# Conditioning layer on one core: one trace sum and two small operations to VectorE, the mask's cast to ScalarE

**Profile.** The page is one execution under the profiler, slowest core; times in us unless marked ns, Lnnn a source line. Parts: engine busy times, 40 slices in busy tenths (PEclk is TensorE's granted clock), DMA queues, the critical chain, the costliest instruction groups (busy, mean ns, idle before and its releaser), DMA issues. The chain is left out here.

```text
span 1126.3 us, 15057 instructions
## 1 busy us (share of the span) xinstructions
PE 939.8 (83%) x4616; PEld 676.5 (60%) x4616; DVE 743.0 (66%) x1523; ACT 470.3 (42%) x843; POOL 663.5 (59%) x495
## 2 busy tenths in 40 slices
PE   5981399999999999988478899998777798999960
PEld 3761289998999899973134555554454465556540
DVE  3547366766676667534578999999874786777620
ACT  2331055445544555354346665666422132233320
POOL 1113415545554555325899999999850577777870
PEclk9885599999999999998689999999876999999995
DMA  2559514444443443223212652344348599997558
GB/s 78 149 185 368 157 47 90 94 117 86 89 96 77 120 90 52 29 57 108 86 51 75 214 159 87 111 136 119 104 140 317 172 254 254 270 260 152 94 72 157
DMA packets 90455, 151.28 MB, mean 134 GB/s; under 512 B 15816, under 2 KB 72848, under 8 KB 87248
## 3 DMA queue, kind: packets, MB, share of 16 engines
q1 hardware_dynamic: 55184, 95.46, 25.9%
q0 software_dynamic: 25104, 39.86, 20.5%
q10 hardware_dynamic: 10096, 15.10, 4.1%
HBM read 115.37 MB, written 43.42 MB: 141 GB/s over the span
## 5 line engine op out<-in xcount | busy, mean ns | idle before, releaser
L628 POOL TENSOR_TENSOR wide<-wide 128x1024 f32<-128x1024 f32 x64 | 156.5, 2459 | 32.1 <-issue 32.1
L1239 DVE TENSOR_TENSOR_SCAN wide<-bank,wide 128x512 f32<-128x512 f32 x128 | 149.4, 1209 | 21.8 <-POOL wide L628 21.8
L855 ACT ACTIVATE h_raw<-bank,b 128x512 f32<-128x512 f32 x128 | 87.9, 688 | 168.3 <-PE bank L1602 165.9
L1194 DVE TENSOR_TENSOR h_lo<-h_raw,h_hi 128x512 fp32r<-128x512 f32 x128 | 87.2, 692 | 93.9 <-ACT h_hi L859 93.9
L1617 PE MATMUL bank<-w_hi,h_hi 128*128 128x256 f32 x512 | 144.3, 282 | 0.1
L1617 PE MATMUL bank<-w_lo,h_hi 128*128 128x256 f32 x512 | 142.1, 277 | 0.0
L1617 PE MATMUL bank<-w_hi,h_lo 128*128 128x256 f32 x512 | 142.0, 277 | 0.0
L602 POOL DMA_INDIRECT x_rows<-ob,put x64 | 110.9, 1733 | 27.3 <-issue 14.3
L636 POOL TENSOR_TENSOR wide<-wide 128x1024 f32<-128x1024 f32 x46 | 108.5, 2358 | 11.9 <-issue 8.2
L879 ACT ACTIVATE wide<-wide,blend 128x512 f32<-128x512 f32 x128 | 84.1, 716 | 59.9 <-POOL wide L628 56.5
L1602 PE MATMUL bank<-ex_hi,w_hi 128*128 128x512 f32 x256 | 100.3, 392 | 4.9 <-issue 4.9
(11 more groups left out here) (230 smaller groups left out, 2034.1 us busy)
## 6 DMA issues: line engine op xcount, KB each, us to landing
wide<-in_mwp SPq DMA_DIRECT2D x40, 512.0 KB, 4.4
wide<-m_rows SPq DMA_DIRECT2D x16, 1024.0 KB, 4.8
w1s<-in_fW SPq DMA_DIRECT2D x8, 1024.0 KB, 5.0
w2s<-in_fW SPq DMA_DIRECT2D x8, 1024.0 KB, 5.3
own<-in_mwp SPq DMA_DIRECT2D x15, 512.0 KB, 4.2
z_rows<-zrow SPq DMA_DIRECT2D x8, 640.0 KB, 7.1
head<-in_mwp SPq DMA_DIRECT2D x9, 512.0 KB, 4.4
xt<-in_x SPq DMA_DIRECT2D x8, 512.0 KB, 3.9
```

Source lines behind the costliest of these rows:

```text
L628: G.tensor_tensor(drive[n % DRIVES], gb[d % 2], md[d // HD][:, d % HD, :].unsqueeze(1).to_broadcast([P, CT, S]), ALU.mult).then_inc(c_u, 1)
L855: A.activation(h1_raw[f % 4][:, :], bank[:, 2 + f % 4, :], ACT.Gelu_apprx_tanh, bias=b1_0[:, bass.ds(e, 1), f]).then_inc(b_h, 1)
L1194: V.tensor_tensor(h1_lo[:, f, :], h1_raw[f % 4][:, :], h1_hi[:, f, :].bitcast(F32), ALU.subtract).then_inc(b_lo, 1)
L1239: o = V.tensor_tensor_scan(dst[:, c, :], decay[:, d:d + 1].to_broadcast([P, S]), drive[(D * b + d) % DRIVES][:, c, :], 0.0, ALU.mult, ALU.add)
```

**Starting point.**

- median of 3 runs: 1133.94 us (1129.67 to 1136.48)
- profiled execution, own time: 1128.04 us
- its span: 1126.3 us
- VectorE busy: 743.0 us, 66% of the span
- GpSimd busy: 663.5 us, 59%
- ScalarE busy: 470.3 us, 42%
- GpSimd products, L628: 64 x 2459 ns
- GpSimd sums, L636: 46 x 2358 ns

**Computes.**

```python
ctx = causal_ema(x, tau_ctx)
wg = sigmoid(concat([x, ctx]) @ Wg.T + bg);  gated = x * wg
mod = 0.5 + sigmoid(gelu(x @ Wn1.T + bn1) @ Wn2.T + bn2)          # 8 values per token
traces = vmap(lambda tau, m: causal_ema(gated * m[..., None], tau))(tau_raws, mod)   # 8 traces
temporal = einsum('dbtc,dc->btc', traces, softmax(blend, axis=0))  # weighted sum of the 8
out = (gelu(x @ Wsoma.T + bsoma) * sigmoid(temporal @ Wtemp.T + btemp)) @ Wout.T
z = (out - mean(out)) / sqrt(var(out) + 1e-05) * gamma + beta
# then: logits = z @ router_w.T, the best 8 of 64 experts, at most 128 tokens per expert
```

**Change tried.** The third sum of each batch moves from GpSimd to VectorE, where it stands directly ahead of the fourth. The two tiny operations on mean and variance move from the head of `rstd_of` (GpSimd) to the end of `stats` (VectorE). The mask's copy to bf16 moves from VectorE's `pick` to ScalarE, behind `exponentials`, for all batches but the last; VectorE's `route_weights`, which overwrites the mask, waits for it.

```diff
@@ GpSimd
             def rstd_of(q):
                 pool.wait_ge(c_mv, level(q))
                 pool.wait_ge(c_no, level(q - 1, TT))
-                G.tensor_scalar(veps1[:, :], mv1[:, :, 1], 4 * EPS, None, ALU.add)
-                G.tensor_scalar(shift1[:, :], mv1[:, :, 0], -1.0, None, ALU.mult)
-                pool.drain()
                 G.tensor_tensor(rstd1[:, :], veps1[:, :], mhalf[:, :], ALU.pow)
...
                 if on(b):
                     add_trace(b, 2)
-                if on(b):
-                    add_trace(b, 3)
@@ ScalarE
+            def mask_out(q):
+                act.wait_ge(c_top, level(q))
+                A.activation(mask_all[:, :, q * TT:(q + 1) * TT].rearrange("p e t -> p t e"), mask[:, :, :], ACT.Copy).then_inc(c_ma, 1)
...
                     exponentials(b - 2)
+                    mask_out(b - 2)
@@ VectorE
                 for j in range(TT):
                     V.bn_aggr(mv1[:, j, :], stat1[:, j, :])
-                dve.drain().then_inc(c_mv, 1)
+                dve.drain()
+                V.tensor_scalar(veps1[:, :], mv1[:, :, 1], 4 * EPS, None, ALU.add)
+                V.tensor_scalar(shift1[:, :], mv1[:, :, 0], -1.0, None, ALU.mult).then_inc(c_mv, 1)
...
                 V.tensor_tensor(mask[:, :, :], rep[:, :, :], lgp, ALU.not_equal).then_inc(c_top, 1)
                 dve.drain()
-                V.tensor_copy(mask_all[:, :, q * TT:(q + 1) * TT].rearrange("p e t -> p t e"), mask[:, :, :])
                 if q == B - 1:
+                    V.tensor_copy(mask_all[:, :, q * TT:(q + 1) * TT].rearrange("p e t -> p t e"), mask[:, :, :])
                     dve.drain()
+                    dve.wait_ge(c_ma, level(B - 2))
...
             def route_weights(q):
                 dve.wait_ge(c_ex, level(q))
+                if q < B - 1:
+                    dve.wait_ge(c_ma, level(q))
...
                 if on(b - 1):
                     stats(b - 1)
                 if on(b):
+                    add_trace(b, 3)
                     add_trace(b, 4)
```

**Predicted.** GpSimd and VectorE were both taken as full where the change acts, GpSimd alone as the limit in the first two steps. From 1134 us, 4 us gained there and 2 us lost over six steady steps gave 1132 us, range 1121 to 1145.

**After the run.** The edit cost 0.77% of the run time.

The changed kernel took 1142.27 us (median of 10 runs, 1138.36 to 1145.08); the kernel before, in the runs beside it, 1133.64 us (10 runs, 1125.73 to 1139.50). The ratio is 1.0077, 95% interval 1.0055 to 1.0100: slower by 0.8%, 8.6 us between the medians.

A forecast was written before the change was run, and what follows sets the result against it.

The forecast's parts named there:

- how often the product slips in: Between VectorE's back-to-back third and fourth sums: a GpSimd operation can start there; neither always nor never was assumed, 37.8 us a step.
- the middle: Steady step between 36.8 us and 38.7 us: 37.8 us taken as likely, six such steps costing about 2 us.
- the wait: VectorE's third sum meeting a running GpSimd product, the two taking turns: about 1.9 us more, a step of 38.7 us.
- a steady step without the wait: VectorE's step when no sum meets a product: 37.46 - 0.82 - 1.62 + 1.60 + 0.20 = 36.8 us.
- The cast's leaving: The mask's cast taken off VectorE: 1.62 us less in each steady step.
- the old idle time for ScalarE's result: VectorE's only idle time in a step, waiting for a ScalarE result: 0.82 us, taken as used up.
- The time given to the slower side: GpSimd starts a 2.35 us product between third and fourth sum, both wait: 1.5 to 2 us more in six steps, 1142 us.
- The first two steps: VectorE has room there and GpSimd alone is the limit: giving up 2.52 us gains about 2 us a step, 4 us in all.
- That GpSimd's time counts only as far as VectorE can follow: Where the change acts both engines are full, VectorE idle only 0.82 us a step, so GpSimd's loss counts only that far.
- The cast on ScalarE costs nothing that can be measured: The mask's cast moved to ScalarE: ScalarE has room for it, no cost added to the forecast.

**Why the prediction was wrong.**

**The outcome and its cause.** The forecast was no measurable change, 1132 us; the measured time was 1142.27 us, a ratio of 1.0077 (1.0055 to 1.0100). The cause is a GpSimd product that starts between the third and the fourth sum on VectorE, which are 0.17 us apart (0.52 us in one step), and makes the fourth take about 3.3 us instead of 1.23 us, in five of six steady steps, 10.0 us in all. Shown three ways: one added wait that holds that product back until the fourth sum is done gave 1.0009 of the time before; a constant in PSUM as the second operand of both sums, so that they do not meet GpSimd at all, gave 0.9998 (two traces are left out of the result there); and the third sum back on GpSimd gave 0.9990.

**A step that failed: how often the product slips in.** The prediction named this mechanism and priced it at 1.9 us a step. Then it took the middle between "always" and "never" for the likely case, 37.8 us a step, and gave a measurable loss a chance of 0.30. The middle was a guess at something the order of the program largely fixes. GpSimd, freed of two tiny operations and of one sum, reaches its next statement early, waits there for the statistics (2.20 to 4.70 us idle) and from then on runs in step with VectorE: power, scale and shift, product. The product starts 0.13 us before the fourth sum is issued in four steps and 0.48 us before it in one; in the sixth it comes 0.10 us late. So the wait cost 10.0 us over six steps, where the middle allowed about 5.7 us. The five steady steps from the second statistics on took 39.8 us on average, where the kernel before took 37.7 us. VectorE's product of mask and exponentials, for which the prediction had no wait, met a GpSimd product in two of them as well, 1.9 us each time; in the kernel before it did so in one.

**What was missed behind it: which part opens the gap.** The two tiny operations on mean and variance were counted as 1.4 us less for GpSimd and 0.2 us more for VectorE, a gain. They are what makes the sum's move expensive. With them back on GpSimd and all else as changed, the kernel took 0.9992 of the time before; with the third sum's move alone and the two operations left where they were, 0.9989. In those kernels the tiny operation and the power are the ones that meet the sums (1.25 us for a normal 0.22, 2.05 us for a normal 1.02), and the product starts 2.4 us behind the fourth sum's start, when that sum has ended. Rows of the kernel before could have warned. Timeline of GpSimd before, power to product, and of VectorE before, two sums back to back in the last batch:

```profile
704.27 1.04 POOL L617 TENSOR_TENSOR rstd_b<-veps,mhalf 128x4 f32<-128x4 f32 x1
705.45 0.20 POOL L619 TENSOR_TENSOR shift_b<-shift_b,rstd_b 128x4 f32<-128x4 f32 x1
705.60 2.35 POOL L628 TENSOR_TENSOR wide<-wide 128x1024 f32<-128x1024 f32 x1
...
825.47 1.23 DVE L1248 TENSOR_TENSOR wide<-wide 128x1024 f32<-128x1024 f32 x1
826.86 1.22 DVE L1248 TENSOR_TENSOR wide<-wide 128x1024 f32<-128x1024 f32 x1 [0.17 <-DVE wide L1248]
```

The product starts 1.33 us behind the power's start and the next sum 1.39 us behind the first one's. If power and third sum both start when the statistics are done, product and fourth sum are due within 0.06 us of each other. That does not say which comes first, but that it would be close in every step.

**A step that failed as well: a steady step without the wait, 36.8 us forecast, 37.6 to 37.9 us measured.** In the kernel with the product held back, three undisturbed steps took 37.86, 37.57 and 37.85 us; of the other two, one took 40.7 us, with 3.20 us idle for a ScalarE result, and one 38.9 us, with a long product of mask and exponentials. The cast's leaving was booked at its 1.62 us. But the next scan does not wait for the cast's end; timeline of VectorE before:

```profile
688.05 2.48 DVE L1239 TENSOR_TENSOR_SCAN wide<-bank,wide 128x512 f32<-128x512 f32 x2
```

It starts 1.20 us after the cast, which started at 686.85. Over the six steady steps the stretch from the last match of the expert search to this scan became 0.9 us shorter on average. Part of that came back as a new wait: ScalarE's cast takes 1.33 us, and VectorE idles for it in five steps of the changed kernel, 0.35 to 1.24 us each. Nor did the old idle time for ScalarE's result vanish everywhere: in the three undisturbed steps it was none, 0.19 and 0.47 us. Over six steps 0.9 us too little is 5.4 us, and the wait was 4.3 us too small; together that is most of the 10.3 us by which the forecast was low (an estimate from these rows). Either alone would have left the time within 0.4% of the one before.

**The time given to the slower side, 1142 us: met partly by luck.** The prediction's own figure for a step with the wait, 38.7 us, gives 1134 - 4 + 6 x 1.24 = 1137 us when all six have it. Its 1142 us puts the wait once more on a step that already held half of one. It met the measured time because the step without the wait was too short by about as much.

**The first two steps: right in kind.** The gain was put at 4 us. From the first product to the first statistics the changed kernel took 62.34 us where the kernel before took 65.46 us, 3.1 us less, and 0.4 us less in the step behind that. This was even so with both sums of the first step meeting a product (3.21 and 3.12 us).

**That GpSimd's time counts only as far as VectorE can follow: right.** GpSimd lost 27 us of busy time, and stands idle 26.6 us ahead of its remaining sums; in the kernel before it was busy nine tenths or more from 563 to 788 us only, eight of the layer's twelve slices; holding its product back by 1.4 to 1.7 us a step took the kernel from 1.0077 to 1.0009 of the time before.

**The cast on ScalarE costs nothing that can be measured: right, for the total.** With the third sum back on GpSimd and the cast left on ScalarE the kernel took 0.9990 of the time before. Putting it back on VectorE beside the moved sum gave 1.0122 (4 runs, 1.0080 to 1.0164): there a cast took up to 2.75 us, beside running products.

**What stays open.** None of the kernels was faster than the one before by more than its interval, though the one with a constant in PSUM for two traces had the shortest layer (319.7 us against 323.4 us in one execution each). A real trace in PSUM was not tried. Why the product lost the race in one of the six steps (0.10 us late instead of 0.13 us early) was not tried.

**What to carry to other kernels.**

Where VectorE and GpSimd both work on SBUF, work that is moved between them is priced by what it will meet, not only by its length: line up, from the durations in the trace, what GpSimd issues at each VectorE instruction with two SBUF inputs. Two such instructions back to back leave a gap that a long GpSimd instruction can take; an order fixed by one more semaphore wait kept the product out here (1.0009 of the time before instead of 1.0077), and sums with their second operand in PSUM took 1.22 us whatever ran beside them. And do not split the difference between two outcomes when the order is set by the program: follow the clock of each engine through one step.

**What the runs showed that was not expected.**

- 0.1 us decides over 2 us. Issued 0.10 us ahead of the product, the sum took 1.23 us and the product 3.33 us; issued 0.13 us behind it, the sum took 3.29 us and the product 2.34 us.
- A GpSimd operation on 128x4 values is stopped just as a big one is: 1.25 us instead of 0.22 us beside a sum, and the power 2.05 us instead of 1.02 us. Taking a cheap operation off an engine can make the kernel slower (1.0077 of the time before with the two tiny operations moved, 0.9992 without), as its delay had kept a larger one out of the way.
- The power on 128x4 values, started by GpSimd 0.02 us ahead of a sum, took its 1.02 us and the sum beside it 1.26 us: issued first, it held nobody back. Issued 0.07 us behind a sum, it took 2.05 us.
- A sum with its second operand in PSUM took 1.22 us in every one of its 16 places, beside products that took their normal length.
- The cast of 128x256 values to bf16 with the order of its axes changed took 1.33 us on ScalarE; on VectorE, with GpSimd out of the way, it took 0.73 us. The exponential of as many values, written in order, took 0.42 us on ScalarE.
